# A graph network of four layers on one core: stage barriers without POOL's drain, and one group of row gathers moved a stage later

**Profile.** One profiled execution on the slowest core, in us unless ns is written; L12 is line 12 of the kernel. 1 busy time (PEld: TensorE's weight loads), 2 busy tenths in 40 slices (PEclk: granted clock), 3 DMA queues, 4 the chain that ended last, 5 costly groups with the idle time before them and its releaser, 6 DMA issues. The chain is left out here.

```text
span 2975.0 us, 35190 instructions
## 1 busy us (share of the span) xinstructions
PE 1904.6 (64%) x8572; PEld 1163.0 (39%) x8572; DVE 2247.8 (76%) x4619; ACT 924.0 (31%) x1921; POOL 2105.9 (71%) x1778
## 2 busy tenths in 40 slices
PE   2778785999995777777773777777773345553000
PEld 1556662444442222222222766666763122222000
DVE  2899994888885999999994888888885998886000
ACT  0454552555552222122211333333331223332000
POOL 0777776777755566656644888888876887788787
PEclk9998987999997999999995555555555555555555
DMA  5344442222221111111111333333334651112222
GB/s 175 106 130 125 126 122 72 54 61 64 65 55 36 32 36 38 38 38 40 40 31 29 46 43 47 46 43 47 46 41 127 230 203 38 20 7 11 14 15 14
DMA packets 186557, 189.79 MB, mean 64 GB/s; under 512 B 115140, under 2 KB 125644, under 8 KB 186208
## 3 DMA queue, kind: packets, MB, share of 16 engines
q1 hardware_dynamic: 86139, 136.76, 14.5%
q0 software_dynamic: 100352, 52.39, 14.3%
HBM read 115.03 MB, written 83.20 MB: 67 GB/s over the span
## 5 line engine op out<-in xcount | busy, mean ns | idle before, releaser
L1414 PE MATMUL bank<-l_z,l_wrel 128*64 128x512 f32 x1568 | 396.8, 629 | 136.6 <-DVE l_z L1319 136.6
L1319 DVE SCALAR_TENSOR_TENSOR l_z<-l_types,relcol,bank 128x2048 f32<-128x2048 f32 x196 | 458.9, 2342 | 12.9 <-PE bank L1437 12.0
L1708 PE MATMUL bank<-l_v,l_equal 128*128 128x65 f32 x1568 | 346.0, 419 | 48.7 <-DVE l_equal L1574 26.3
L1548 POOL DMA_INDIRECT sum_table<-l_sums,l_add_ring x196 | 316.9, 1617 | 82.7 <-issue 58.2
L1708 PEld LDWEIGHTS bank<-l_v,l_equal 128*128 128x128 f32 x1568 | 338.2, 332 | 66.5 <-issue 66.5
L673 POOL DMA_INDIRECT out_dram<-slots,last_idx x196 | 317.0, 1617 | 66.5 <-issue 62.9
L673 POOL DMA_INDIRECT x_table<-slots,last_idx x196 | 195.0, 995 | 212.4 <-DVE slots L1367 163.7
L668 POOL DMA_INDIRECT slots<-in_x_dram,src_idx x196 | 220.3, 1124 | 134.8 <-issue 127.8
L668 POOL DMA_INDIRECT slots<-sum_table,src_back x196 | 251.6, 1284 | 70.4 <-issue 57.4
L673 POOL DMA_INDIRECT x_table<-l_x,last_idx x196 | 202.1, 1031 | 94.1 <-issue 54.4
L1945 PE MATMUL bank<-flip,l_h 128*64 128x128 f32 x392 | 95.0, 424 | 241.7 <-DVE l_h L136 241.7
(11 more groups left out here) (266 smaller groups left out, 4343.3 us busy)
## 6 DMA issues: line engine op xcount, KB each, us to landing
x_table<-res SPq DMA_DIRECT2D x96, 256.0 KB, 2.1
sum_table<-l_zeros SPq DMA_DIRECT2D x49, 292.5 KB
l_types<-type_row SPq DMA_DIRECT2D x49, 256.0 KB, 3.3
l_key_row<-src_row SPq DMA_DIRECT2D x49, 256.0 KB, 3.8
l_node_sums<-sum_table SPq DMA_DIRECT2D x16, 780.0 KB, 6.5
rows<-in_x_dram SPq DMA_DIRECT2D x48, 256.0 KB, 2.6
l_outs<-x_table SPq DMA_DIRECT2D x16, 768.0 KB, 8.3
out_dram<-l_outs SPq DMA_DIRECT2D x16, 768.0 KB, 3.7
```

Of the source, the lines that this page charges most:

```text
L1319: vec.scalar_tensor_tensor(out=z[:, n % 2], in0=types[:, g.buf], scalar=k.relcol[:, n * WIDE:n * WIDE + 1], in1=k.bank[g.buf][:, :].unsque ...
L1414: pe.matmul(k.bank[3 + g.buf][at:at + D, :], wrel[:, n, :], z[:, n // WIDE % 2, n % WIDE, :], start=n < 2, stop=n >= PAIRS - 2).then_inc(z ...
L1548: pool.indirect_dma_start(k.sum_table[:, :], bass.IndirectOffsetOnAxis(ap=add_ring[:, g.buf, t:t + 1], axis=0), sums[:, g.buf, t, :], None ...
L1708: mm = pe.matmul(k.bank[5 * g.buf][:, t * (D + 1):(t + 1) * (D + 1)], equal[:, u, t * P:(t + 1) * P], v[:, u, :], start=u == 0, stop=u == ...
```

**Timings so far.**

| what | value |
|---|---|
| time, median of 3 | 2977.64 us (2977.17 to 2978.8) |
| profiled execution | 2976.67 us, its span 2975.0 us |
| busy | DVE 76%, POOL 71%, PE 64%, PE weight load 39%, ACT 31% |
| dense pass: barrier ahead of it opens / POOL's last gather begins, takes | 70.2 us / 476.49 us, 0.95 us |
| dense pass: drain begins, takes: ACT; DVE; PE | 461.5, 0.6; 464.5, 0.7; 462.2, 2.3 us |
| first work of layer 0: DVE; POOL | 483.82; 484.38 us |
| end of layer 0: DVE's drain begins; SP's | 919.4; 886.5 us |
| prepare's end: POOL's drain begins, takes; SP's drain begins | 39.7 us, 46 ns; 70.1 us |
| a gather in the dense pass | 0.95 us, 0.30 us to the next |
| POOL's last scatter to the output begins, takes | 2967.39 us, 1.57 us |

**Task.**

```
h = relu(layernorm(x)); x = x + L0(h)   # gather h[src], h[dst], edge MLP, segment sum, node MLP
h = relu(layernorm(x)); x = x + L1(h)   # gather h[src], weights by relation, mean over dst, self term
h = relu(layernorm(x)); x = x + L2(h)   # cosine attention: scores of h[src].h[dst], softmax over src, sum
h = relu(layernorm(x)); x = x + L3(h)   # gather h[src], linear, mean over dst, relu, layer norm
```

**Modification.**

`EARLY` goes from 37 to 36, which takes the 8 gathers (4 tiles, 2 each) of group 36 out of the dense pass and puts them into layer 0's sequence; `LATE_TILES` goes from 48 to 52. All six blocks are opened with `no_gpsimd_drain=True`: POOL joins the barrier at their ends without draining first; the other engines drain as before.

```diff
-EARLY = 37
+EARLY = 36
 LATE_TILES = (EG - EARLY) * TG
...
-        with nc.Block() as block:
+        with nc.Block(no_gpsimd_drain=True) as block:
             @block.sync
             def _(sp):
```

**Forecast.** The prediction took POOL, with its drain, as last at the barriers ending the dense pass and the layers, and VectorE as layer 0's pace. Savings 11.4 + 22.2 = 33.6 us; 2977.6 - 33.6 = 2944 us, range 2938 to 2956.

**Effect.** Faster: a run takes 0.97% less time than it did.

The changed kernel took 2947.6 us (median of 4, 2945.2 to 2951.2) against 2977.4 us for the kernel before on the same chip (median of 4, 2973.9 to 2978.8): a ratio of 0.9903, 95% interval 0.9886 to 0.992, 29.8 us less. Timed once more later, beside the kernel before again, it stood at 0.9919 (0.9904 to 0.9933).

A forecast was written before the change was run, and what follows sets the result against it.

The forecast's parts named there:

- each layer's barrier waits for nothing but POOL's drain: Ends of layers 0 to 3: POOL's drain after landed scatters holds each barrier; removal saves 7.6, 6.2, 4.3, 4.1, together 22.2 us.
- the drain's time might only be put off: Stated doubt: POOL does the drain work later anyway, before its next gathers; part of the slower case, 2988 us, slower 0.02.
- the end of the program might still wait for the last drain: Stated doubt at the program's end: the last drain is still waited for, so 4.1 us of the gain return.
- the dense pass's barrier would open with SyncE: End of dense pass: without POOL's drain the barrier opens near 472.1 us, with SyncE's last store, in place of 483.4.
- The size of 11.4 us: Dense pass's barrier: the time forecast to be saved by opening near 472.1 us in place of 483.4.
- The "perhaps 2 more": Dense pass: perhaps 2 us more saved if SyncE's stores land sooner with fewer gathers beside them.
- eight gathers fewer let POOL issue its last one near 467.4 us: Dense pass: eight gathers fewer, 1.25 us from one to the next; the last gather had ended at 477.4 us.
- the moved gathers cost layer 0 nothing: Layer 0: two more gathers a step, about 2.6 us, fit POOL's 3.5 us idle time over four more steps; cost near zero.

**Why the prediction was right, and where it was loose.**

The main cause of the gain is POOL's drain, gone from the end of the dense pass and of the four layers. With the drains alone taken out and no gather moved, the kernel took 2936.9 us against 2974.2 for the kernel before (ratio 0.9866), and on another chip 2947.0 against 2968.5 (0.9917), where the full change took 2946.2. The moved gathers add nothing on top of it that these runs can tell.

The forecast was 2944 us, in a range of 2938 to 2956; 2947.6 was measured. That the two lie so near is in part luck: 33.6 us less were forecast, and the same pair of kernels came out 29.8 us apart the first time and 22.3 us apart (2968.5 and 2946.2) the second.

- That each layer's barrier waits for nothing but POOL's drain: right. At the end of layer 0 the opening came 0.3 us after POOL's wait for its scatters once the drain was gone (910.3 to 910.6 us). The forecast took the four drains at 7.6, 6.2, 4.3 and 4.1 us, 22.2 in all. The drains out at those four ends alone made the kernel 24.4 us faster by medians (16 to 26 by the interval), and over eight traces the four stages were 24.0 us shorter without them. In the first pair of traces the sum is 18.6, with 3.5 of 6.2 in layer 1 and 2.7 of 4.3 in layer 2. For layer 1 this is scatter: without its drain it took between 649.8 and 661.2 us in six traces, the longer the more VectorE's many short waits for TensorE and ScalarE added up to (18.0 to 28.4 us), and the one of the changed kernel was the longest. Layer 2 without its drain took 668.3 to 673.0 us in six traces, mean 670.9, against 675.0 and 675.7 with it, 4.4 us less by the means.
- That the drain's time might only be put off: it isn't. After layer 0's barrier POOL's first gather starts 0.8 us behind the opening with the drain and without it. With the drain put back at that one place layer 0 took 445.3 us, against 437.7 to 440.2 in the five traces without it, and layer 1 behind it took 653.3, no less than the 649.8 of the shortest without.
- That the end of the program might still wait for the last drain: it doesn't; layer 3 fell from 705.3 to 700.8 us.
- That the dense pass's barrier would open with SyncE: right. In all five traces without the drain it opened 0.2 to 0.3 us behind SyncE's own drain. The size of 11.4 us put on it is not borne out as a steady figure, since it was taken from one trace in which POOL's last gather ended late, at 477.4 us. The first pair of traces gave 9.6 us. The same dense pass, drain in place, had that gather end at 468.7 in another run and its barrier open at 476.1 rather than 483.6; the drain held the barrier for 3.2, 6.6 and 11.5 us in the three traces that have it. By the mean of all eight traces the stage was 3.7 us shorter without the drain. By the times it looks larger: with no gather moved and the drains of prepare and of the dense pass left in, the kernel took 2949.8 us against 2936.9 with all out, 12.9 us more on one chip. Prepare's drain was 50 ns there, so this would be the dense pass's; the intervals of some 5 us each, and layer 1's scatter, leave its size open. The "perhaps 2 more" from stores that land sooner did not appear: SyncE was ready 403.6 us into the stage after the change, 401.9 before, and 401.6 to 407.6 in the other four traces without the drain.
- That eight gathers fewer let POOL issue its last one near 467.4 us and so be ready in time: this step failed. With the drain out, POOL's sequencer joined the barrier ahead of its engine. With no gather moved and all drains out, the barrier opened at 476.1 us, 2.6 us before POOL's last gather of the stage ended, and layer 0 was 438.4 us long (440.2 when it was run again, and 437.7 in both traces with the move). With the eight moved, the last one ended at 457.0 us in the changed kernel, not near 467.4, and the barrier opened no sooner for it: it waited for SyncE. The row that hints at it was there before: POOL's drain had started at 467.5 us, while its engine had gathers left until 477.4. The Trainium skill, "Perfetto Trace Analysis", section "Sequencer-only Instruction (DRAIN, etc)", has the profiler's start of such an instruction as the moment at which its semaphores are satisfied and it begins to execute on the sequencer. These rows fit it, as the drain's start lies 9.9 us ahead of the last gather's end. The move alone, with the drains in, took 2961.5 us, ratio 0.9952. There POOL's engine counts, since the drain ended 5.3 to 7.3 us behind its last gather in the three traces that have it; that this is where the move gains is likely but not shown. The two halves do not add up: alone they gave 12.7 and 37.3 us on one chip, and together they gave no more than the drains alone on the other.
- That the moved gathers cost layer 0 nothing: right. It steps at 8.52 us before and after, since VectorE sets the pace (POOL is idle for 3.5 us before a result of VectorE in the first step without gathers, before and after), and was 446.4 us long with the move and the drains against 445.6 before.

What stays open is what sets POOL's pace in the dense pass, whose last gather ended up to 10 us apart for the same 296 gathers (468.7 to 478.7 us) and up to 14 us apart for the same 288 (457.0 to 471.3), and why the ratio of the same program differs by half a per cent between two sets of runs, which were on different chips. The intervals above each hold for one set.

**What to carry to other kernels.**

At a barrier, read the sequencers' rows of its line and not only the engines' work. In this kernel the last to arrive set it, and a drain of POOL behind indirect DMAs (gathers and scatters whose rows are chosen by an index) was worth 4 to 8 us at each of four ends. It was safe to leave out here because POOL already waits for its scatters to land, and because the stage behind the dense pass waits for the gathers by semaphore. Before two changes that act on the same barrier are added up, ask whether one makes the other moot; and size a term on more than one trace where the wait depends on how two long streams happened to end.

**What the runs showed that was not expected.**

At three of four ends, a POOL drain's length after all of POOL's scatters had landed was the same to the nanosecond in the kernel before and in the one with the gathers moved and every drain in: 6248 ns at the end of layer 1, 4290 ns of layer 2 and 4084 ns of layer 3. Only at layer 0 did it vary: 7565 ns before, 8218 with the gathers moved, and 6273 with that drain alone put back. Why is open. Drains of the other engines at the same barriers took 7 ns (SyncE, layer 0) to 4.1 us (TensorE's weight side, layer 2), and did not count, since each had ended before POOL was through with its scatters.

The engine's record of an indirect DMA ends before its data has landed. The Trainium skill, "Perfetto Trace Analysis", section "DMA Instruction — SWDGE (GPSIMD)", puts the profile's end of such an instruction where the descriptors have been generated, not where the data has moved. The trace agrees: after the change POOL's last scatter of layer 0 starts at 908.12 and takes 0.98 us, and POOL's wait for it is over by 910.3, 1.2 us later.
